# Appending each superchunk's bins in DRAM in place of scattering blocks of 8 slots, in a two-layer graph kernel

### Which function is being tuned?

```python
N_NODES, N_EDGES, D = 6250, 200000, 128          # dst is sorted with the edges by construction, src is random
h = relu(layernorm(x))
# layer 0: mean over neighbours, then one matmul
msg     = h[concat(dst, self)] * concat(ones, 2 * ones)
reduced = segment_sum(msg, concat(src, self)) / count
x = x + relu(concat([reduced, h]) @ kernel + bias)
h = relu(layernorm(x))
# layer 1: attention over the same edges, 8 heads of 16
q, k, v = (h[src] @ Wq.T + bq), (h[dst] @ Wk.T + bk), (h[dst] @ Wv.T + bv)
e   = exp(clip(q . k / 4, -10, 10))
out = segment_sum(e / (segment_sum(e, src)[src] + 1e-8) * v, src) + h
x = x + (normalise(out) * gamma + beta)
```

### What was edited?

Bins are no longer padded to blocks of 8 within a superchunk: a superchunk's slots are packed (125 tiles become 122, in the last superchunk 103 become 99). Each superchunk's `vT` is written to DRAM. From there SyncE copies, for each of the 49 bins, a fixed length of RUN = 15,616 slots, DRAM to DRAM, from where the bin begins to the end of that bin's stretch so far. What lies behind the run is overwritten by the next superchunk's copy, which waits for the copies before it. A stretch's memory is filled with zeros ahead of it. At the end 128 zeros are written behind each of the 49 bins. 13 gathers by GpSimd, at the end of layer 0's block, fetch 128 tiles of slots each from the stretches. Layer 0 has 1563 gathers, layer 1 has 1611. The slot bins that layer 0 needs come from a matmul in place of a comparison and a reduction on VectorE.

```diff
-slot_tiles = lambda k: -(-((tiles_of(k) * P + BINS * (BLK - 1)) // BLK) // JS)
+slot_tiles = lambda k: -(-(min((k + 1) * T * P, N_EDGES) - k * T * P) // P)
...
-TILES = (N_EDGES + CHUNKS * BINS * (BLK - 1) + BINS * (P - 1)) // P
+TILES = (N_EDGES + BINS * (P - 1)) // P
+RUN = T * P
+CAPT = -(-(N_EDGES + RUN + P) // P)
+LOCAL = P * P + RUN
+RUN_LOT = 12
...
-    sorted_d = dram("sorted_blocks", [DUMP + CHUNKS * CHUNK_BLOCKS, BLK], FP32)
+    local_d = dram("sorted_chunk", [2, LOCAL], FP32)
+    bins_d = dram("slots_by_bin", [(BINS * CAPT + P) * P], FP32)
...
             def _(sp):
...
+                def fill(j):
+                    a, b = j * RUN, min((j + 1) * RUN, CAPT * P)
+                    sp.dma_start(bins_d[0:BINS * CAPT * P].rearrange("(b c) -> b c", b=BINS)[:, a:b],
+                                 local_d[0:1, P * P:P * P + b - a].to_broadcast([BINS, b - a]))\
+                      .then_inc(s_fill[j % 2], 16)
...
+                def append_runs(k):
+                    sp.wait_ge(s_vTs, k + 1)
+
+                    if k >= 2:
+                        sp.wait_ge(s_cp[k % 2], 16 * BINS * (k // 2))
+                    sp.dma_start(local_d[k % 2, 0:P * P].rearrange("(p c) -> p c", c=P), vT[:, k, :])\
+                      .then_inc(s_loc[k % 2], 16)
+                    sp.wait_ge(s_loc[k % 2], 16 * (k // 2 + 1))
+                    sp.wait_ge(s_runs, k + 1)
+
+                    for j in (k, k + 1):
+                        sp.wait_ge(s_fill[j % 2], 16 * (j // 2 + 1))
+                    if (k + 2) * RUN < CAPT * P:
+                        fill(k + 2)
+
+                    if k:
+                        sp.wait_ge(s_cp[(k - 1) % 2], 16 * BINS * ((k - 1) // 2 + 1))
+                    for a, b in pieces(BINS, RUN_LOT):
+                        begin = numbers(run_row[0:1, k % 2, 0, a:b], RUN)
+                        to = numbers(run_row[0:1, k % 2, 1, a:b], (BINS - 1) * CAPT * P + N_EDGES)
+                        for i in range(b - a):
+                            sp.dma_start(bins_d[bass.ds(to[i], RUN)], local_d[k % 2, bass.ds(begin[i], RUN)])\
+                              .then_inc(s_cp[k % 2], 16)
+
+                fill(0)
+                fill(1)
+                base_rows(0)
+                base_rows(1)
+                for k in range(CHUNKS):
+                    if k + 2 < CHUNKS:
+                        base_rows(k + 2)
+                    append_runs(k)
+                sp.wait_ge(s_ends, 1)
+                sp.wait_ge(s_cp[(CHUNKS - 1) % 2], 16 * BINS * ((CHUNKS - 1) // 2 + 1))
+                for a, b in pieces(BINS, 2 * RUN_LOT):
+                    to = numbers(end_row[0:1, a:b], (BINS - 1) * CAPT * P + N_EDGES)
+                    for i in range(b - a):
+                        sp.dma_start(bins_d[bass.ds(to[i], P)], bins_d[BINS * CAPT * P:BINS * CAPT * P + P])\
+                          .then_inc(s_end, 16)
...
             def _(g):
...
-                g.wait_ge(s_zero, 48)
-                for k in range(EARLY):
-                    g.wait_ge(s_dest, k + 1)
-                    for j in range(JS):
-                        g.indirect_dma_start(out=sorted_d,
-                                             out_offset=bass.IndirectOffsetOnAxis(dest[:, k, j:j + 1], 0),
-                                             in_=vT[:, k, j * BLK:(j + 1) * BLK], in_offset=None)\
-                         .then_inc(s_sc[k % 2], 16)
+
+                g.wait_ge(s_zero, 16 * 5)
+                g.wait_ge(s_nrow, 1)
+                g.wait_ge(s_end, 16 * BINS)
+                g.wait_ge(s_inc, CHUNKS)
+                for i, (a, b) in enumerate(quads):
+                    for j in range(a, b):
+                        g.indirect_dma_start(out=vT[:, j, :], out_offset=None, in_=bins_d.rearrange("(r c) -> r c", c=P),
+                                             in_offset=bass.IndirectOffsetOnAxis(nat_row[:, j:j + 1], 0))\
+                         .then_inc(s_nat[i], 16)
...
-            @block.gpsimd
-            def _(g):
-                for k in range(EARLY, CHUNKS):
-                    for j in range(JS):
-                        g.indirect_dma_start(out=sorted_d,
...
-            @block.sync
-            def _(sp):
-                view = sorted_d[0:DUMP, :].rearrange("(c p j) w -> p c (j w)", p=P, j=JS)
-                for i, (a, b) in enumerate(quads):
-                    sp.dma_start(nat[:, a:b, :], view[:, a:b, :]).then_inc(s_nat[i], 16)
...
```

More of the change, by code:

```diff
@@ L69 @@
 SLOT_TILES = TT * P
-DUMP = SLOT_TILES * JS
-CHUNK_BLOCKS = P * JS
 assert GROUPS * G <= SLOT_TILES and slot_tiles(0) + 1 <= P
-EARLY = 2
+assert SLOT_TILES - N_EDGES // P <= P
 REGS = 24
@@ L127, in build @@
     vT = sbp(placed, "vT", [P, CHUNKS, P], FP32)
-    dest = sbp(placed, "dest", [P, CHUNKS, JS], I32)
+    nat_row = sbp(placed, "nat_row", [P, TT], I32)
     sorting = ExitStack()
@@ L139, in build @@
     iota_l = sbp(sorting, "iota_l", [P, P], FP16)
-    block_id = sbp(sorting, "block_id", [P, JS], FP32)
     tcol = sbp(sorting, "tcol", [P, 1], FP32)
+    tcol_less = sbp(sorting, "tcol_less", [P, 1], FP32)
     tcol_b = sbp(sorting, "tcol_b", [P, 1], BF16)
@@ L144, in build @@
     iota_256 = sbp(sorting, "iota_256", [P, INC], FP32)
-    dump_at = sbp(sorting, "dump_at", [P, CHUNKS], FP32)
+    bin_at = sbp(sorting, "bin_at", [P, BINS], FP32)
     tile_id = sbp(sorting, "tile_id", [P, TT], FP32)
@@ L153, in build @@
     s_x = sem("s_x")
-    s_sc = [sem(f"s_sc{i}") for i in range(2)]
+    quads = pieces(TT, 4)
+    s_nat = [sem(f"s_nat{i}") for i in range(len(quads))]
     zeros = vT[:, :, :].rearrange("p a b -> p (a b)")
@@ L209, in _ @@
                 iota(iota1[:, :], pattern=[[1, P]], base=1, channel_multiplier=0)
[L210 removed]
+                iota(tcol_less[:, :], pattern=[[1, 1]], base=-1, channel_multiplier=1)
                 iota(tcol[:, :], pattern=[[1, 1]], base=0, channel_multiplier=1)
@@ L243, in build @@
         cnt_b = table("cnt_b", [BINS], FP16)
-        nbc_i = sbp(phase, "nbc_i", [BINS, 1], I32)
-        nbc = sbp(phase, "nbc", [BINS, 1], FP16)
-        lbs = sbp(phase, "lbs", [BINS, 1], FP32)
+        n_of = sbp(phase, "n_of", [BINS, 1], I32)
+        nbc_i = sbp(phase, "nbc_i", [BINS, 2], I32)
+        nbc = sbp(phase, "nbc", [BINS, 2], FP16)
+        lbs = sbp(phase, "lbs", [BINS, CHUNKS], FP32)
+        lbs_i = sbp(phase, "lbs_i", [BINS, 1], I32)
+        lb2_i = sbp(phase, "lb2_i", [BINS, 2], I32)
+        lb2 = sbp(phase, "lb2", [BINS, 2], FP32)
+        at_tile = sbp(phase, "at_tile", [BINS, 2, P], FP16)
+        from_slot = sbp(phase, "from_slot", [BINS, P], FP16)
         base_i = sbp(phase, "base_i", [BINS, T], I32)
@@ L286, in build @@
         hk3 = table("hk3", [2 * LOT, ROW], BF16)
[L288 to L299, removed]
+        reach = oh[:, :, :, :].rearrange("p a b t -> p (a b t)").bitcast(FP32)[:, 0:TT * BINS]\
+            .rearrange("p (n m) -> p n m", m=BINS)
+        cum = table("cum", [BINS], FP32)
+        nb = table("nb", [BINS], FP32)
+        run_row = sbp(phase, "run_row", [1, 2, 2, BINS], I32)
+        end_row = sbp(phase, "end_row", [1, BINS], I32)
         tl_i = table("tl_i", [BINS], I32)
@@ L302, in build @@
         tend = table("tend", [BINS], FP32)
-        tb = table("tb", [BINS], FP32)
-        tb16 = table("tb16", [BINS], FP32)
+        step_b = table("step_b", [BINS], FP32)
+        ones_t = table("ones_t", [BINS], FP32)
         bt_f = table("bt_f", [TT], FP32)
         bt_i = table("bt_i", [TT], I32)
-        moved = table("moved", [JS], FP32)
+        moved = table("moved", [TT], FP32)
         s_more = sem("s_more")
@@ L354, in build @@
         s_bw2 = sem("s_bw2")
-        s_dest = sem("s_dest")
+        s_bof = sem("s_bof")
+        s_bins = sem("s_bins")
+        s_runs = sem("s_runs")
+        s_loc = [sem(f"s_loc{i}") for i in range(2)]
+        s_cp = [sem(f"s_cp{i}") for i in range(2)]
+        s_fill = [sem(f"s_fill{i}") for i in range(2)]
+        s_ends = sem("s_ends")
+        s_end = sem("s_end")
+        s_nrow = sem("s_nrow")
         steps = [(k, a, b) for k in range(CHUNKS) for a, b in pieces(tiles_of(k), PB)]
@@ L394, in _, with base_rows @@
                       .then_inc(s_zero, 16)
[L395 to L398, removed]
+                for i in range(2):
+                    sp.dma_start(local_d[i, P * P:LOCAL].rearrange("(p c) -> p c", c=P), zeros[0:T, 0:P])\
+                      .then_inc(s_zero, 16)
+                slots_at = bins_d.rearrange("(r c) -> r c", c=P)
+                sp.dma_start(slots_at[BINS * CAPT:BINS * CAPT + P, :], zeros[:, 0:P]).then_inc(s_zero, 16)
+                sp.wait_ge(s_zero, 16 * 5)
+                def fill(j):
[3 more added lines that the diff above has]
+                      .then_inc(s_fill[j % 2], 16)
+                def base_rows(k):
                     m = tiles_of(k)
@@ L410, in _, with numbers @@
                       .then_inc(s_row[k % 2], 16)
+                def numbers(row, top):
```

(125 more changed lines are left out.)

50 lines of the change are left out of this document (8 added, 42 removed).

### Where does the old version spend its time?

One profiled execution on the slowest core, in us unless ns is written; L12 is line 12 of the kernel. 1 busy time (PEld: TensorE's weight loads), 2 busy tenths in 40 slices (PEclk: granted clock), 3 DMA queues, 4 the chain that ended last, 5 costly groups with the idle time before them and its releaser, 6 DMA issues. The chain is left out here.

```text
span 4749.7 us, 85427 instructions
## 1 busy us (share of the span) xinstructions
PE 2844.6 (60%) x21214; PEld 2273.4 (48%) x21214; DVE 3227.1 (68%) x8717; ACT 1861.5 (39%) x5591; POOL 3385.6 (71%) x3493
## 2 busy tenths in 40 slices
PE   5565665765666566554360666666666666666662
PEld 4444544544444454443240555555555555555552
DVE  7767666766766766657280777777777777777777
ACT  4343544454354355444350333333333333333332
POOL 1677777777777777777676777777777777777771
PEclk9666656656665666555585777777777767778775
DMA  2232232232233223333210333333333333333344
GB/s 82 68 75 71 74 78 73 73 80 72 72 75 77 72 75 78 78 76 73 65 58 19 106 106 106 106 106 106 106 106 106 106 106 106 106 106 106 106 102 59
DMA packets 188065, 406.40 MB, mean 86 GB/s; under 512 B 62879, under 2 KB 104739, under 8 KB 187620
## 3 DMA queue, kind: packets, MB, share of 16 engines
q0 software_dynamic: 163856, 380.19, 30.7%
q1 hardware_dynamic: 22196, 20.03, 1.4%
q10 hardware_dynamic: 1568, 0.72, 0.1%
HBM read 384.19 MB, written 16.53 MB: 84 GB/s over the span
## 5 line engine op out<-in xcount | busy, mean ns | idle before, releaser
L456 POOL DMA_INDIRECT got<-hk_table,dst x1603 | 1599.1, 998 | 579.8 <-issue 468.3
L1379 POOL DMA_INDIRECT kv<-kv_table,dst_i x1647 | 1557.6, 946 | 513.7 <-issue 500.2
L1554 PE MATMUL bank<-wv_s,oh_f 128*128 128x136 f32 x3294 | 729.8, 375 | 660.6 <-DVE wv_s L1421 657.1
L666 DVE TENSOR_TENSOR acc<-acc,bank 128x129 f32 x2227 | 646.7, 290 | 680.6 <-PE bank L923 377.4
L1554 PEld LDWEIGHTS bank<-wv_s,oh_f 128*128 128x128 f32 x3294 | 592.1, 258 | 755.2 <-DVE wv_s L1421 753.9
L921 PE MATMUL bank<-got,oh 128*128 x2227 | 609.3, 277 | 517.7 <-DMA got<-hk_table,dst 210.9
L1015 ACT ACTIVATE away<-iota,negx 128x128 bf16<-128x128 f32 x2227 | 720.2, 386 | 0.0
L1543 PE MATMUL bank<-q,ohT 128*128 x4941 | 586.0, 268 | 68.7 <-ACT ohT L1495 45.8
L1400 DVE TENSOR_TENSOR prod<-bank,kv 128x384 f32<-128x384 f32 x549 | 305.3, 556 | 447.6 <-DMA kv<-kv_table,dst_i 435.2
L922 PE MATMUL bank<-got,oh 128*128 x2227 | 608.9, 277 | 0.3
L923 PE MATMUL bank<-got,oh 128*128 x2227 | 608.3, 277 | 0.3
(11 more groups left out here) (216 smaller groups left out, 3538.9 us busy)
## 6 DMA issues: line engine op xcount, KB each, us to landing
kv<-kv_table,dst_i POOLq DMA_INDIRECT x1647
got<-hk_table,dst POOLq DMA_INDIRECT x1603
kv_table<-qkv SPq DMA_DIRECT2D x12, 512.0 KB, 3.0
hk_table<-hk POOLq DMA_DIRECT2D x6, 772.0 KB, 5.1
sorted_blocks<-vT,dest POOLq DMA_INDIRECT x208
out<-o SPq DMA_DIRECT2D x12, 256.0 KB
sorted_blocks<-vT SPq DMA_DIRECT2D x1, 832.0 KB
src_i<-in_src SPq DMA_DIRECT2D x1, 781.0 KB, 4.4
```

Source lines behind the costliest of these rows:

```text
L456: g.indirect_dma_start(out=got[:, (tile0[k] + t) % RING0, :], out_offset=None, in_=hk_d, in_offset=bass.IndirectOffsetOnAxis(dst0[:, k % 2 ...
L666: v.tensor_tensor(out=o, in0=o, in1=bank[5 + u % 3][:, i * W0:(i + 1) * W0], op=ALU.add)\
L1379: g.indirect_dma_start(out=kv[:, r, i, :], out_offset=None, in_=kv_d, in_offset=bass.IndirectOffsetOnAxis(dst_i[:, t:t + 1], 0))\
L1554: ins = t.matmul(bank[4 + u % 2][:, i * W:(i + 1) * W], oh_f[:, u % 4, i, :], wv_s[:, u % 2, i, :], start=True, stop=True)
```

### What were the times without the change?

| | |
|---|---|
| time, median of 3 runs | 4750.03 us (4749.73 to 4752.69) |
| the profiled execution: its own time, and its span | 4751.41 us, 4749.7 us |
| GpSimd (POOL) busy | 3385.6 us, 71% of the span |
| VectorE (DVE) busy | 3227.1 us, 68% |
| TensorE (PE) matmuls busy | 2844.6 us, 60% |
| ScalarE (ACT) busy | 1861.5 us, 39% |
| layer 0's gathers, layer 1's gathers | 1603, 1647 |
| scatters of blocks | 208 (32 in layer 0's block, 176 between the layers) |

### Did it help?

The edit hardly moved the run time (-0.2%).

The kernel takes 4740.9 us (median of 26 runs, 4733.7 to 4746.8) against 4750.7 us of 26 runs before in the same series: a ratio of 0.998, 95% interval 0.9974 to 0.9986. It is 0.2% faster, by 10 us: clear of the noise, and far from the 180 us that had been forecast. The profiled execution took 4738.3 us, with a span of 4736.4 us.

What follows compares the result with a forecast made beforehand. It took GpSimd's gathers to pace both layers and scatters to bound between them. Removals of 48 + 45 + 110 + 15 = 218 us, less 40 for new DMA work, gave 4750 - 178 = 4572 us; predicted 4570, between 4510 and 4690.

Steps and rivals of the forecast that it cites:

- Layer 1: Layer 1's gathers: dropping the padding to 8 removes 36 of them at 1.26 us each, about 45 us.
- Between the layers: Block between the layers, where scatters bound: 110 us of waiting goes, and 15 us less wait for x.
- 110 us for the wait that the scatters caused: Between the layers: TensorE's 110.6 us wait for sorted slots goes, as 13 gathers replace 32 scatters; 110 us saved.
- 15 for x: Between the layers: ScalarE's 46.2 us wait for x shrinks by 15 us with no scatters in the DMA queues.
- The start: Start of the kernel: the first two fills, ahead of the first bases in SyncE's queue, may delay it 20 to 30 us.
- Contention may cost another 10 to 20: New copies and fills, some 82 MB written beside the gathers' queues (30.7% busy), may cost another 10 to 20 us.
- 48 us for 40 gathers of layer 0: Layer 0: 40 gathers removed at 1.36 us are about 54 us, counted as 48 since other engines share the pace.
- The strongest other way, copies on one engine each, 4960 us: Each copy on one DMA engine, over 190 us per superchunk against 165, gives 390 us back: 4960 us; slower 0.10.

### Why the prediction missed

The forecast was 4570 us, between 4510 and 4690; the kernel took 4740.9. The main cause is the fill of the bins' stretches with zeros: 12 transfers of 3 MB inside layer 0, each of which held up the gathers. With the stretches made so short that only 4.3 MB are filled, all at the start, and the copies as they were, the kernel took 4600.1 us.

**Layer 1: right.** 36 gathers fewer were put at 45 us, from 1.26 us each. The stretch from first to last gather fell from 2058.1 to 2013.3 us, 44.8, at 1.25 us a gather in both kernels.

**Between the layers: right in its sum, partly by luck.** 110 us for the wait that the scatters caused and 15 for x made 125; from layer 0's last gather to layer 1's first the time fell by 119.9 us. The 110 came: TensorE had waited 110.6 us for the sorted slots, and now waits 6.6 us for the next block. The 15 for x did not: 18 us pass from the issue of its load to its use in both kernels. The idle time that the forecast took for a slow load was in part the wait for the block to begin. What made up for it had been put at nothing: layer 0's block ended 30.7 us after its last gather in place of 50.2, as 13 gathers in 16 us stand where 32 scatters took 41.

**The start: nearly right.** The first two fills were said to delay it by 20 to 30 us; layer 0's first gather came 16.7 us later. With copies of 8 KB and one fill of 1.6 MB it came at 132.7 us, against 131.2 before.

**"Contention may cost another 10 to 20": this is the step that failed.** It was sized as if bytes set it: some 82 MB beside a queue that is busy for 30.7%. Measured, copies of 8 KB in place of 61 KB changed the time by 3 us (4738.0 us), while taking away 38 of the 42 MB of fill gave 140.8 us. All the bytes of both, with the 12 later fills cut into 588 pieces issued between the copies, took 4613.7 us. What counted was how the fill meets the gathers. It was one transfer of 49 rows of 61 KB, and it ran on 7 of the 16 DMA engines: it left 56 packets, 49 rows and 7 completions, and with only such fills in flight the DMA share was 0.43. With the same 3 MB at the same moment in pieces of 3.9 KB on all 16, the kernel took 4647.7 us. How much of that comes from the number of engines and how much from the shorter pieces was not separated. Nor does any run show the way in which a row holds up a gather. In the code a gather counts as landed only when its semaphore has risen by the full 16, so one late part is enough to delay it; that this is what happens is argued and not shown.

The Trainium skill states the rule for the number of engines in "DMA: Bandwidth & Descriptors", section "Why a DMA increments its semaphore by 16 and not by 1": a transfer runs on the largest number of engines, up to 16, that divides the outermost dimension of both sides. For 49 rows that is 7 and for 16 it is 16; the counts of 56 and 800 packets of a fill agree. The same page, in "Queues, rings and completion order", has each engine take turns between its queues a packet at a time; that would leave a gather's small packets behind rows of 61 KB. The runs agree in direction, but no run shows one engine's turns.

A second reason is in the kernel: the lead of the gathers is short. From the code, a slot of the ring is kept for up to 48 of TensorE's steps after its tile came, and the ring has 64. That leaves about 16 tiles, 20 us at 1.25 us a gather. This fits GpSimd's stop after the fill at 1060 us, but no run with a larger ring was made.

**"48 us for 40 gathers of layer 0": failed too.** It took GpSimd's gathers for what sets layer 0's pace, and multiplied the gathers removed by that pace, 1.36 us. With short stretches and copies of 8 KB, and again with the copies left out, 1563 gathers took 2187 us from first to last; 1603 had taken 2173.3 before. In the first of these GpSimd's gathers with their issue did shrink, from 2067.4 to 1997.8 us, and its other idle time grew from 111.5 to 194.6 us, more than was saved. So part of the 1.36 us was waiting for the rest of the loop, and the removal did not show: the stretch grew by some 14 us. GpSimd's waits for TensorE are above those before (189.4 against 102.1 us, 200 to 2250 us), and so are TensorE's for gathers (349.7 against 295.5). The change also altered a superchunk's sorting (the slots' bins come from a matmul now, and the runs are listed), and no run takes that apart from the packing. What in the loop sets the time stays open.

**The strongest other way, copies on one engine each, 4960 us: not so.** Leaving out the 637 copies took 20384 packets away (44596 to 24212), 32 for each, which is 16 pieces and 16 completions; so they ran on 16 engines. It was the fill that ran on few, and that was not considered.

The two failed terms explain the miss: 4572 predicted, plus 62 for layer 0's pace (48 + 14), plus some 110 for the fill inside layer 0 above the 10 to 20 allowed (128.4 measured between the kernels with long and short stretches), gives 4744. Layer 1, the stretch between the layers and the start were off by 0, 5 and some 8 us.

### What carries over to other kernels?

Price a background transfer by its shape and its moment before its bytes: make the outermost dimension a multiple of 16, keep the pieces small (the two were not tested apart), and issue it in parts when a stream with a short lead, like these gathers, shares the engines. Here small pieces, issued one by one, were worth 127 us at the same 101 MB. And do not multiply removed work by the mean pace of a loop in which the engines wait for each other: see first how much of that pace is the wait.

### What did the hardware show that was not expected?

DMA bytes paced by the issuing engine were nearly free: 49 copies of 61 KB, one each 1.1 us, beside the gathers cost at most 3 us more in all than copies of 8 KB (4740.9 against 4738.0 us).

With the copies of the runs to the stretches left out, the sorted slots are zeros, and by the code all of layer 1's gathers read the same row of the table. They then took 1.66 us each ((5158.6 - 2485.5) / 1610) in place of 1.25, with the DMA engines busy throughout at 79 GB/s; the usual rows have a share of 0.37 at 106 GB/s. From 3000 to 3200 us, the copies left out, and then the kernel after:

```profile
3000.00:3200.00 200.00, 112.51 (x705) 97.50 (x704) 110.77 (x320) 47.60 (x159) 112.56 (x119) 0.59 1.00 79
```

```profile
3000.00:3200.00 200.00, 126.52 (x954) 110.08 (x954) 145.39 (x424) 64.06 (x212) 151.31 (x160) 0.76 0.37 106
```

So a gather of one row 128 times was slower than one of spread rows in this run, and a run with zeroed indices does not tell what a gather costs.
